# A new order of the engines' work in a round of the delta rule

**Profile.** The page is one execution under the profiler, slowest core; times in us unless marked ns, Lnnn a source line. Parts: engine busy times, 40 slices in busy tenths (PEclk is TensorE's granted clock), DMA queues, the critical chain, the costliest instruction groups (busy, mean ns, idle before and its releaser), DMA issues. The chain is left out here.

```text
span 2734.0 us, 45604 instructions
## 1 busy us (share of the span) xinstructions
PE 2408.2 (88%) x15017; PEld 1628.7 (60%) x15017; DVE 1624.3 (59%) x3341; ACT 1197.8 (44%) x3219; POOL 694.4 (25%) x640
## 2 busy tenths in 40 slices
PE   6899898999999988997699966469999999999877
PEld 3455565455555544655355644348888888888744
DVE  2455545555555566775477646647766677666534
ACT  4455222555555554553355424224444444444322
POOL 1001001000000017772467512113323233232200
PEclk9999999999999998998799986579999999999969
DMA  4100000000000000000000000000000100001000
GB/s 124 37 4 0 12 17 7 4 5 4 4 4 4 4 1 1 1 0 3 1 1 0 0 3 0 1 33 36 7 31 35 36 1 35 36 1 36 1 1 15
DMA packets 22691, 37.29 MB, mean 14 GB/s; under 512 B 5632, under 2 KB 15904, under 8 KB 20544
## 3 DMA queue, kind: packets, MB, share of 16 engines
q1 hardware_dynamic: 22592, 36.06, 4.1%
HBM read 34.87 MB, written 1.18 MB: 13 GB/s over the span
## 5 line engine op out<-in xcount | busy, mean ns | idle before, releaser
L880 DVE TENSOR_REDUCE full_neg_max<-psum 128x2 f32<-128x1024 f32 x128 | 156.7, 1224 | 91.9 <-PE psum L699 91.0
L2586 ACT COPY delta_defect<-psum 128x512 f32<-128x512 f32 x160 | 93.6, 585 | 263.7 <-PE psum L2448 263.7
L2448 PE MATMUL psum<-delta_system,delta_inverse 128*128 128x128 f32 x1280 | 176.1, 280 | 16.5 <-DVE delta_inverse L2728 12.9
L2459 PE MATMUL psum<-delta_inverse,delta_defect 128*128 128x128 f32 x1280 | 174.1, 279 | 16.5 <-ACT delta_defect L2586 16.5
L2459 PEld LDWEIGHTS psum<-delta_inverse,delta_defect 128*128 128x128 f32 x1280 | 157.7, 191 | 38.7 <-ACT delta_defect L2586 36.6
L828 ACT ACTIVATE full_probs<-psum,full_neg_max 128x512 f32<-128x512 f32 x256 | 174.2, 690 | 2.4 <-DVE full_neg_max L880 2.4
L2728 DVE SCALAR_TENSOR_TENSOR delta_inverse<-delta_inverse,psum 128x512 f32<-128x512 f32 x160 | 109.0, 681 | 109.6 <-PE psum L2459 109.6
L2448 PEld LDWEIGHTS psum<-delta_system,delta_inverse 128*128 128x128 f32 x1280 | 155.3, 191 | 30.2 <-DVE delta_inverse L2728 29.7
L713 PEld LDWEIGHTS psum<-identity,full_probs 128*128 128x128 f32 x1024 | 112.1, 140 | 94.9 <-issue 89.3
L2686 DVE SCALAR_TENSOR_TENSOR delta_kq<-psum,rule_w_conv,delta_kq 128x511 f32<-128x511 f32 (+2 forms) x192 | 142.9, 745 | 41.7 <-ACT delta_kq L2563 40.5
L885 DVE COPY full_probs_t<-psum 128x512 f32<-128x512 f32 x128 | 88.5, 691 | 127.6 <-PE psum L713 127.5
(11 more groups left out here) (407 smaller groups left out, 5674.3 us busy)
## 6 DMA issues: line engine op xcount, KB each, us to landing
delta_product<-decay_rows SPq DMA_DIRECT2D x8, 1024.0 KB, 5.3
delta_decay<-decay_rows SPq DMA_DIRECT2D x8, 1024.0 KB, 7.1
eight_w<-in_w_experts SPq DMA_DIRECT2D x8, 384.0 KB, 3.0
all_pairs_w_land<-in_w_attn SPq DMA_DIRECT2D x8, 256.0 KB, 2.6
rule_w_in<-in_w_in SPq DMA_DIRECT2D x8, 256.0 KB, 2.4
window_w_qkv<-in_w_qkv_local SPq DMA_DIRECT2D x2, 768.0 KB, 4.4
x_tok<-in_tokens SPq DMA_DIRECT2D x4, 256.0 KB, 2.8
past_w_land<-in_w_attn SPq DMA_DIRECT2D x4, 256.0 KB, 2.6
```

Of the source, the lines that this page charges most:

```text
L880: nc.vector.tensor_reduce(neg_max[:, s % STEPS, :], score_banks[s % 2][:, :, 0:width(s)], AX_X, ALU.max, negate=True).then_inc(max_ready, 1)
L2448: tick = nc.tensor.matmul(defect_bank[:, bass.ts(t, P)], x[:, t, :], w[:, t, :])
L2459: tick = nc.tensor.matmul(r_bank[:, bass.ts(t, P)], defect[:, t, :], x[:, t, :])
```

**Old kernel.**

| | us |
|---|---|
| median of 3 runs | 2735.52 |
| lowest run | 2732.97 |
| the profiled execution | 2735.78 |
| its span | 2734.0 |
| TensorE busy (matmul) | 2408.2, 88% |
| VectorE busy | 1624.3, 59% |
| ScalarE busy | 1197.8, 44% |
| GpSimd busy | 694.4, 25% |
| Newton products in the trace, first to last start | 1813.8 to 2585.7 |

**Reference program.**

```python
# cut to what matters
mixed = conv1d_causal(hidden_states @ qkv_w.T, conv_w)        # 4 taps, per channel
q, k, v = split(mixed)                                         # 8 heads x 128
z = hidden_states @ z_w.T
def step(S, inp):                                              # one token
    q_t, k_t, v_t, beta_t, alpha_t = inp
    S = S * alpha_t[..., None, None]
    kv = jnp.einsum('bhk,bhkv->bhv', k_t, S)
    S = S + jnp.einsum('bhk,bhv->bhkv', k_t, (v_t - kv) * beta_t[..., None])
    o_t = jnp.einsum('bhk,bhkv->bhv', q_t, S)
    return (S, o_t)
o = scan(step)                                                 # over the tokens
o = o * rsqrt(mean(o * o) + EPS) * norm_w * (z * sigmoid(z))
out = o @ out_w.T
```

**Change tried.** The lists of the engines are put in another order, and the window's edge is moved, so that pieces written under `new` or `mid` come under `mid` or `old` one window later. No product, copy or update is added or left out. On TensorE a projection stands between the halves or the steps of Newton's steps 1 to 3 each, the transposition of V is between the halves of step 1, that of K behind `double(new, 0)`. On ScalarE the silu of Z and the scaling of the keys come after the first defect's copy. On VectorE the taps of V stand later, around `update(mid, 5)`. GpSimd does the keys' and queries' decay and the start of the inverse one window later. The order of two broadcast loads is exchanged, and the first pieces of the closing layer norm are moved between the last windows.

```diff
@@ -2360,16 +2360,16 @@
                     if not isinstance(head, int):
                         sp.dma_start(w_in[:], dram["w_in"][src, :, :, :]).then_inc(w_in_loaded, 16)
                         sp.dma_start(w_conv[:], dram["w_conv"][src, :, :, :]).then_inc(w_in_loaded, 16)
+                    wait(sp, d_ready, 1, first, 0)
+                    sp.sem_inc(place_free, 1)
+                    sp.dma_start(decay[:].rearrange("p t c -> p (t c)"), rows[src, 0, :, :].rearrange(
+                        "h t c -> (h t c)").partition_broadcast(P)).then_inc(decay_loaded, 16)
                     wait(sp, kq_decayed_ready, 1, first, 0)
                     sp.sem_inc(place_free, 1)
                     at_least(sp, last_ready, head)
                     sp.sem_inc(place_free, 1)
                     sp.dma_start(product[:].rearrange("p t c -> p (t c)"), rows[src, 1, :, :].rearrange(
                         "h t c -> (h t c)").partition_broadcast(P)).then_inc(product_loaded, 16)
-                    wait(sp, d_ready, 1, first, 0)
-                    sp.sem_inc(place_free, 1)
-                    sp.dma_start(decay[:].rearrange("p t c -> p (t c)"), rows[src, 0, :, :].rearrange(
-                        "h t c -> (h t c)").partition_broadcast(P)).then_inc(decay_loaded, 16)
                     wait(sp, out_ready, 1, first, 0)
                     sp.sem_inc(place_free, 1)
                     if not isinstance(head, int):
@@ -2508,43 +2508,43 @@
                     tick.then_inc(out_ready, 1)
 
                 def window(new, mid, old):
+                    if old: to_state(old, 0)
+                    if old: result(old, 0)
+                    if mid: measure(mid, 1)
+                    if old: from_state(old, 1)
+                    if mid: transpose_v(mid)
+                    if old: solve(old, 1)
+                    if mid: double(mid, 1)
+                    if old: to_state(old, 1)
+                    if new: project(new, K)
+                    if mid: measure(mid, 2)
+                    if old: result(old, 1)
                     if old: from_state(old, 2)
-                    if new: project(new, K)
                     if mid: double(mid, 2)
                     if old: solve(old, 2)
                     if new: project(new, Q)
                     if old: to_state(old, 2)
+                    if mid: measure(mid, 3)
                     if old: result(old, 2)
-                    if mid: measure(mid, 3)
                     if old: from_state(old, 3)
+                    if mid: double(mid, 3)
+                    if old: solve(old, 3)
                     if new: project(new, V)
-                    if old: solve(old, 3)
-                    if mid: double(mid, 3)
                     if old: result(old, 3)
+                    if mid: measure(mid, 4)
                     if new: gram(new)
-                    if mid: measure(mid, 4)
+                    if mid: double(mid, 4)
                     if new: project(new, Z)
-                    if mid: double(mid, 4)
                     if new: turn(new)
+                    if mid: measure(mid, 5)
                     if new: attend(new)
-                    if mid: measure(mid, 5)
-                    if new: transpose_v(new)
-                    if new: transpose_k(new)
                     if mid: double(mid, 5)
                     if old: transpose_gated(old)
                     if new: measure(new, 0)
                     if mid: solve(mid, 0)
                     if old: project_out(old)
-                    if mid: to_state(mid, 0)
                     if new: double(new, 0)
-                    if mid: result(mid, 0)
-                    if mid: from_state(mid, 1)
-                    if new: measure(new, 1)
-                    if mid: solve(mid, 1)
-                    if new: double(new, 1)
-                    if mid: to_state(mid, 1)
-                    if mid: result(mid, 1)
-                    if new: measure(new, 2)
+                    if new: transpose_k(new)
 
                 pe.wait_ge(constants_ready, 2)
                 windows(pe, window)
@@ -2604,24 +2604,24 @@
                     nc.scalar.copy(gated_t[:], by_tile(o_bank)).then_inc(gt_copied, 1)
 
                 def window(new, mid, old):
+                    if old: scale_by_beta(old, 1)
+                    if mid: copy_v(mid)
+                    if new: first_tap(new, K)
                     if mid: copy_defect(mid, 2)
-                    if new: first_tap(new, K)
                     if old: scale_by_beta(old, 2)
                     if new: first_tap(new, Q)
                     if mid: copy_defect(mid, 3)
+                    if old: scale_by_beta(old, 3)
                     if new: first_tap(new, V)
-                    if old: scale_by_beta(old, 3)
+                    if mid: copy_defect(mid, 4)
                     if old: square(old)
-                    if mid: copy_defect(mid, 4)
-                    if new: silu(new)
                     if mid: copy_defect(mid, 5)
-                    if new: copy_v(new)
-                    if new: decay_k(new)
                     if old: copy_gated(old)
                     if new: copy_defect(new, 0)
+                    if new: silu(new)
                     if mid: scale_by_beta(mid, 0)
+                    if new: decay_k(new)
                     if new: copy_defect(new, 1)
-                    if mid: scale_by_beta(mid, 1)
 
                 act.wait_ge(constants_ready, 2)
                 windows(act, window)
@@ -2663,14 +2663,15 @@
                                             ALU.mult).then_inc(z_ready, 1)
 
                 def window(new, mid, old):
+                    if mid: start_inverse(mid)
+                    if old: decay_kq(old)
                     if new: strict(new)
-                    if new: decay_kq(new)
+                    if mid: scale_z(mid)
+                    if not new and not mid:
+                        for g in range(B - 1):
+                            join_up.root(pool, g)
                     if old: inverse_root(old)
-                    if new: start_inverse(new)
-                    if new: scale_z(new)
-                    if not new:
-                        for g in (0, 1) if mid else (2, 3):
-                            join_up.root(pool, g)
+                    if not new and not mid: join_up.root(pool, B - 1)
 
                 windows(pool, window)
 
@@ -2778,38 +2779,44 @@
                     if mid: update(mid, 2)
                     if new: tap(new, K, 2)
                     if old: next_state(old, 2)
-                    if new: tap(new, K, 3)
-                    if old: right_side(old, 3)
+                    if not new and mid:
+                        dve.wait_ge(added, B * (H - 1) + 1)
+                        join_up.statistics(dve, 0)
                     if not new and not mid:
                         join_up.normalize(dve, 0)
+                    if new: tap(new, K, 3)
+                    if new: tap(new, Q, 1)
+                    if old: right_side(old, 3)
+                    if new: tap(new, Q, 2)
+                    if mid: update(mid, 3)
+                    if not new and mid:
+                        dve.wait_ge(added, B * (H - 1) + 2)
+                        join_up.statistics(dve, 1)
+                    if not new and not mid:
                         dve.wait_ge(added, B * (H - 1) + 3)
                         join_up.statistics(dve, 2)
                         join_up.normalize(dve, 1)
-                    if new: tap(new, Q, 1)
-                    if new: tap(new, Q, 2)
-                    if new: tap(new, V, 1)
-                    if mid: update(mid, 3)
                     if new: tap(new, Q, 3)
                     if new: first_x(new)
                     if old: mean(old)
-                    if new: tap(new, V, 2)
-                    if new: tap(new, V, 3)
                     if mid: update(mid, 4)
                     if new: make_system(new)
                     if old: gate_out(old)
                     if not new and not mid: join_up.normalize(dve, 2)
+                    if new: tap(new, V, 1)
+                    if mid: update(mid, 5)
                     if new: decayed_scores(new)
-                    if mid: update(mid, 5)
+                    if new: tap(new, V, 2)
+                    if new: tap(new, V, 3)
                     if old: add(old)
+                    if new: update(new, 0)
                     if mid: next_state(mid, 0)
-                    if new: update(new, 0)
                     if mid: right_side(mid, 1)
                     if new: update(new, 1)
                     if mid: next_state(mid, 1)
-                    if not new:
-                        for g in (0, 1) if mid else (3,):
-                            dve.wait_ge(added, B * (H - 1) + (g + 1))
-                            join_up.statistics(dve, g)
+                    if not new and not mid:
```

(2 more changed lines are left out.)

**Estimate beforehand.** TensorE was taken to set the pace, with about 2.6 us of holes in a 24.39 us round; filling most saves 1.4 us, 32 times, 45 us, and next to nothing at the ends: 2690 us, range 2664 to 2716.

**Outcome.** Run time went down by 1.5%.

The kernel takes 2694.09 us instead of 2734.24 us (medians of four runs each): a ratio of 0.9847, 95% interval 0.9834 to 0.9859, 40 us or 1.5% less. 2690 us was forecast, with a range of 2664 to 2716. (One of the runs of before lay far off, at 12104.28 us. It is left out of the ratio but counts in the median of 2734.24; without it that median is 2732.97 and the difference 39 us.)

What follows compares the result with a forecast made beforehand.

Steps and rivals of the forecast that it cites:

- TensorE sets the pace, and its holes are the reserve: TensorE, busy 192.84 of 200 us, issues about 21.8 us of work per 24.39 us round; about 2.6 us are holes.
- two or three small products: Early Newton steps: only these stand between a step's halves, so weight loads wait 0.64 us for ScalarE, 0.52 for VectorE.
- A round of 23.0 us, 1.4 us less: Steady round: most early-step holes get the 0.9 to 1.0 us of other work each wants, leaving about 23.0 us.
- The holes of steps 2 and 3: TensorE in Newton steps 2 and 3 of the new order: holes of about 0.3 us still left.
- The turn of the round: Where one round passes to the next: 0.2 us hole left, VectorE's taps and addition standing before an update.
- Around step 5: Newton step 5 in the new order: 0.2 us hole left, VectorE's taps and addition standing before an update.
- 32 times, 45 us: Whole kernel: the 1.4 us gained per round, taken 32 times, gives 45 us.
- a late load for the new head: Slower case, at each head: VectorE's later taps delay the head's weights; the time is then about 2755 us.
- Next to nothing at the ends: Kernel's start and finish, outside the 32 rounds: the change gains next to nothing there.
- VectorE could hold it up: Slower case: V's taps, scores and addition between two Newton updates cost 2 us more per round; about 2755 us.

**Why the prediction was right.**

The main cause: in the early Newton steps TensorE waited for ScalarE's copy or VectorE's update with only one to three small products to do, and the new order puts longer independent pieces there. A steady round fell from 24.39 to 23.15 us. With the projection of K put back behind `measure(2)`, and ScalarE's first tap of K with it, a round took 23.93 us and the kernel 2713.4; with the transposition of V alone taken out of step 1's gap 23.42 us and 2700.6; with both 24.20 us and 2724.9. So 1.05 of the 1.24 us go when these two pieces go back.

- *TensorE sets the pace, and its holes are the reserve.* Right. The pieces' bare pitches (the time to the next start where nothing is missing) add up to 21.8 us; the 2.6 us left over were really idle issue time, though the busy share read 96%. After, 1.4 us are left. One reading was a little off: not two or three small products stood between the halves of every early step, but a single one, `solve`, between `measure(1)` and `double(1)`.
- *A round of 23.0 us, 1.4 us less.* The mechanism was right and the term a little too large: 23.15 us, 1.24 less. The sum did not add up either: 21.8 us of work and the holes that were named, 1.0 us, make 22.8 and not 23.0, and the 0.2 on top, which has no source, brought the forecast nearer. The holes of steps 2 and 3 were put at about 0.3 us each and are that (0.17 of waiting and 0.10 for the first weight load that then lies open). The turn of the round was put at 0.2 and is at most that (0.06 and 0.10). Around step 5 0.2 was forecast, from VectorE's work ahead of an update, and 0.29 was found, but of another cause: 0.09 ahead of `measure(5)`, 0.25 us after VectorE's update had ended, and 0.20 ahead of `double(5)`, although ScalarE's copy of the corner had ended over 0.6 us before that started (2294.30 and 2294.91). There full and half-size groups of products meet, and their first weight loads were not hidden. Missed was step 1: `solve` still waits 0.1 us for `right_side` even behind the transposition, and `double(1)` comes 0.1 us late behind it. Small holes of 0.05 us or less make the rest.
- *32 times, 45 us.* The 31 rounds between the first and the last `make_system` gave back 35.7 us (753.06 to 717.36), against 38.4 by the steady rounds (31 times 1.24). The 2.7 us between are the loads of the decay rows, which now land after the scan that wants them. The prediction had a late load for the new head only as its way to a slower kernel, and there for the weights; the weights' load, issued in front, held nothing up. With the decay rows' load issued first, ahead of V's taps, the 31 rounds took 714.5 us, 2.9 less, and the kernel 2691.6.
- *Next to nothing at the ends.* Too small: 5 us. The very first scan of the layer waits 8.81 us for its decay rows instead of 11.43, since their load is now issued before that of the other rows, the running products of the decays, and not behind it; from the layer's first projection to the first `make_system` it is 13.97 us instead of 17.71, and as the layer itself began 0.4 us later in this execution (its start varies by some us from one profiled execution to the next), the first `make_system` comes 3.3 us earlier. From the last `make_system` to the end it is 166.8 us instead of 168.7. The spans add up: 3.3 + 35.7 + 1.9 = 40.9 us. So the total came closer (40 for 45 us) than its terms by luck: the rounds gave 9 us less than forecast, and the ends 5 more.
- *VectorE could hold it up.* It does not as the change has it, but the margin is thin. With the taps of V put back in front of `update(4)`, and TensorE's new order kept, one hole of 1.3 us opened before `measure(5)`, a round took 24.39 us again and the kernel 2727.7. The kernel is still 7 us under the one before, in part as the ends gained all the same: from the layer's first projection to the first `make_system` it is 14.67 us instead of 17.71.

What stays open is what each of the other moved pieces gives. The last 0.2 us of the gain per round are their balance, and of TensorE's other pieces none was tried alone. One is large in the trace: behind `double(0)` the transposition of K shrank a hole of 0.50 us to 0.06. Whether the 0.44 us would be lost without it is not shown. Nor was ScalarE's or GpSimd's new order undone by itself.

**What to carry to other kernels.**

Where a chain goes back and forth between TensorE and another engine, measure the bare way there and back (here 1.8 to 1.9 us for a half that takes 0.9), count the independent work in each gap, and spread the long pieces over the gaps instead of standing them where the chain has enough company; judge TensorE by the starts of its products, as the busy share hides holes. Move the other engines' pieces with them: two taps, together 1.5 us, ahead of a link of the chain took back the whole gain of a round. And when a piece moves late in a round, look at what loads wait for it.

**What the runs showed of the hardware that was not expected.**

A group of products that had to wait for its weights' source costs 0.10 us more than the wait itself: 0.99 to 1.00 us to the next start for four tiles instead of 0.89. Its first weight load isn't hidden. Two groups of the changed kernel, one that waited (`measure(1)`, whose products start at 2276.68) and one that did not (`double(1)`, at 2278.76):

```profile
2276.67 0.97 PEld L2448 LDWEIGHTS psum<-delta_system,delta_inverse 128*128 128x128 f32 x8
...
2278.65 0.97 PEld L2459 LDWEIGHTS psum<-delta_inverse,delta_defect 128*128 128x128 f32 x8
```

The load leads the products by 0.11 us in the group that did not wait, and by nothing in the one that did, whose second product then comes 0.21 us behind the first instead of 0.11. Before the change six places of a round had this, 0.6 us in all, and after it four, and a fifth (`attend`) behind a half-size group, which the list of waits does not show. The other way round, a wait of a weight load of 0.53 us behind a 512-column projection costs nothing: the projection started 0.86 us before the next product, which is its bare pitch.

Two loads of 1024 KB issued close together take longer than each alone: before, the decay rows, second by 0.5 to 1.0 us, landed 7.1 us after their issue (median) and the running products, issued first, after 5.3. After the change the decay rows follow about 1.2 us behind the head's weights, as the running products did before, and landed in 5.7 us, and the running products, issued alone in all heads but the first, in 4.6. With the decay rows issued ahead of the weights, alone too in all heads but the first, they landed in 4.7.
